# Two layers, adapter, attention and gated experts: order and waits at both ends of the attention loop

### Which function is being tuned?

```python
# layer 0: adapter chosen per batch, then top-2 low-rank experts
y = einsum('bsi,boi->bso', x, weight[adapter_ids])
w = softmax(top_k(y @ gate_w.T, 2)) spread over 8 experts
x = x + y @ base_w.T + base_b + 2 * sum_e w_e * (y @ A_e.T) @ B_e.T
# layer 1: attention over a paged cache of 512 keys and the 128 own ones
q, k, v = x @ Wq.T, x @ Wk.T, x @ Wv.T          # 32 query heads, 8 key heads of 128
q, k = rope(rmsnorm(q)), rope(rmsnorm(k))
o = softmax(q @ [k_cache, k].T * SCALE, masked) @ [v_cache, v]
y = o @ Wo.T
# layer 1: top-16 of 64 experts of rank 8
gate = softmax(top_k((y @ Wq_w.T) @ keys.T, 16)) spread over 64 experts
x = x + 2 * ((y @ A_w.T) * gate) @ B_w.T
```

### What does the change do?

At the start, the first copy of y goes ahead of a weight's high part and a sine on ScalarE, and the third batch's load goes ahead of the first attention weight chunk. At the border of layer 0 and attention, unit 0's scale factors and rotated keys are computed inside the last batch, its first scores wait for each pass's own factors, the last transposed x1 moves from `b_o` to `b_y` with its wait moved to the unit's end, and ScalarE's work is set in another order. In the last unit, the output's normalization goes ahead of the first gate and the output product waits for each pass. In the expert layer, products wait for high and low parts one by one, and the last results are split around the last gate.

```diff
-    p_x_last = b_o[:, :].rearrange("p (k n) -> p k n", k=KT)
+    p_x_last = b_y[:, :].rearrange("p (k n) -> p k n", k=KT)
...
+        load_w(2)
         load_wg(0, 0)
-        load_w(2)
...
+            if n == B - 1:
+                unit0_norms()
             wait_alone(pool, s_tick_pool, (s_wh, n + 1))
             G.tensor_tensor(wg_lo[:, bass.ds(n * CH, CH)], wg_raw[:, slot], wg_hi[:, bass.ds(n * CH, CH)].bitcast(F32),
...
                 finish(n - 1, before)
+            if after is not None:
+                after()
...
-            gates(n, None if n == 0 else 1 - slot, rotate_q if n == B - 1 else None)
+            gates(n, None if n == 0 else 1 - slot, rotate_q if n == B - 1 else None,
+                  unit0_k if n == B - 1 else None)
...
-        rotate_k()
-        finish_k()
...
             y_hi(n)
             if n == 0:
+                act.wait_ge(s_red, 1)
+                A.activation(trig[0], red[0], ACT.Sin).then_inc(s_trig, 1)
...
-            chunk_hi(n, slot)
+            if n == 1:
+                chunk_hi(0, 0)
             if n > 0:
+                chunk_hi(n, slot)
                 store_x1(n - 1)
...
+        y_copy(0)
         act.wait_ge(s_low_w, 16)
         A.activation(lg_hi, lg_raw, ACT.Copy).then_inc(s_whi, 1)
-        act.wait_ge(s_red, 1)
-        A.activation(trig[0], red[0], ACT.Sin).then_inc(s_trig, 1)
-        y_copy(0)
...
-    p_o = b_o[:, :]
+    p_o = [b_y[:, :] if n == B - 2 else b_o[:, :] for n in range(B)]
...
-            pe.wait_ge(s_ylo, n + 1)
+            pe.wait_ge(s_yhi, n + 1)
...
+                if m == 2 * KT:
+                    pe.wait_ge(s_ylo, n + 1)
...
+        def result(n, passes=(0, 1, 2)):
+            for m in passes:
+                if m == 0:
+                    pe.wait_ge(s_zhi, n + 1)
+                    if n > 0 and n != B - 2:
+                        pe.wait_ge(s_res, n if n < B - 1 else n - 1)
+                if m == 2:
+                    pe.wait_ge(s_zlo, n + 1)
+                i, j = PASSES[m]
+                for k in range(KT):
+                    mm = PE.matmul(p_o[n], zT[i][:, k], b_w[j][:, k], start=(m == 0 and k == 0), stop=(m == 2 and k == KT - 1))
+                if m == 2:
+                    mm.then_inc(s_o, 1)
...
-                if n < B - 1:
-                    turn_y(n + 1)
+                if n == B - 1:
+                    result(n - 2, (0,))
+                    turn_q(n)
+                    result(n - 2, (1,))
+                    key_scores(n)
+                    result(n - 2, (2,))
+                    turn_z(n - 1)
+                    continue
+                turn_y(n + 1)
...
+            if inside_chain is not None:
+                inside_chain()
             wait_alone(dve, s_tick_dve, (s_g, GS * n + 7), (s_e, n + 1))
...
+        def late_parts():
+            add_x1(B - 3)
+            z_lo(B - 2)
...
+                if n == B - 1:
+                    copy_scores(n)
+                    gated(n, late_parts)
+                    continue
...
+            z_lo(B - 1)
             add_x1(B - 2)
-            z_lo(B - 1)
             add_x1(B - 1)
...
+                        if first and h == 0 and m == 1:
+                            pe.wait_ge(s_klo, u + 1)
+                            pe.wait_ge(s_qkl, 2 * u + 1)
+                        if first and h == 0 and m == 2:
+                            pe.wait_ge(s_qkl, 2 * u + 2)
...
-                pe.wait_ge(s_ol, u + 1)
+                pe.wait_ge(s_oh if last else s_ol, u + 1)
...
+                    if last and m == 2 * REP:
+                        pe.wait_ge(s_ol, u + 1)
...
-                pe.wait_ge(s_klo, u + 1)
-                pe.wait_ge(s_qkl, 2 * u + 2)
-                scores(u, (0, 1))
+                if n == "first":
+                    pe.wait_ge(s_kch, u + 1)
+                    pe.wait_ge(s_qkh, 2 * u + 2)
+                else:
+                    pe.wait_ge(s_klo, u + 1)
+                    pe.wait_ge(s_qkl, 2 * u + 2)
+                scores(u, (0, 1), n == "first")
...
                 pe.wait_ge(s_vs, u + 1)
-                if rest:
-                    rest[3]()
                 pv(u, par, 0)
...
                 for k in range(1, KTILES):
                     pv(u, par, k)
+                if rest:
+                    rest[3]()
...
-                if rest:
-                    rest[2]()
-                if more:
-                    loads(u, par)
-                if n != "last":
-                    own(u + 1, 1 - par)
+                    if h == 1 and n == "first":
+                        own_kv(u + 1, 1 - par)
+                if n == "first":
+                    own_q(u + 1)
+                elif n != "last":
+                    if more:
+                        loads(u, par)
+                    own_kv(u + 1, 1 - par)
+                    own_q(u + 1)
                 for k in range(KTILES):
                     p_hi(u, k)
                     if k == 1 and rest:
+                        rest[2]()
                         rest[3]()
+                        loads(u, par)
...
+            y_hi(0)
             for h in range(REP):
...
-                if h == 0:
-                    y_hi(0)
...
             y_hi(1)
+            out_hi(u)
             exponential(0)
-            out_hi(u)
...
+            def unit0_k():
+                rotate_k(0, 0)
+                finish_k(0, 0)
...
+            out_norm(LAST)
             gated(0)
-            out_norm(LAST)
...
+            def unit0_norms():
+                pool.wait_ge(s_c, 5)
+                norms(0, 0)
+                add_q(0)
```

More of the change, by code:

```diff
@@ L294, in schedule, with gpsimd @@
             step(n, n % 2)
-    def gpsimd(pool):
+    def gpsimd(pool, unit0_norms):
         G = nc.gpsimd
@@ L331, in gpsimd, with vector @@
                 load_v(nc, pool, t, keep, 1, 1)
-    def vector(dve, rotate_q, rotate_k, finish_k):
+    def vector(dve, rotate_q, unit0_k):
         V = nc.vector
@@ L370, in tables, with gates @@
                                    scalar=(1.0 if half else -1.0), in1=other, op0=ALU.mult, op1=ALU.mult).then_inc(s_tables, 1)
-        def gates(n, before=None, between=None):
+        def gates(n, before=None, between=None, after=None):
             logits = p_lg[:, E0 * R0:NLG]
@@ L522, in step @@
                 cached_hi()
+        y_copy(0)
         act.wait_ge(s_low_w, 16)
         A.activation(lg_hi, lg_raw, ACT.Copy).then_inc(s_whi, 1)
-        act.wait_ge(s_red, 1)
-        A.activation(trig[0], red[0], ACT.Sin).then_inc(s_trig, 1)
-        y_copy(0)
         schedule(step)
         x1T_hi(B - 2)
[L532 to L536, removed]
+        return ((lambda: store_x1T(B - 2)), (lambda: low_parts(B - 1)), (lambda: store_x1(B - 1)), (lambda: x1T_hi(B - 1)),
+                (lambda: store_x1T(B - 1)))
     def tensor(pe, project_kv, project_q):
@@ L817, in z_lo, with gated @@
             V.tensor_tensor(zT[1], p_zT, zT[0].bitcast(F32), ALU.subtract).then_inc(s_zlo, 1)
-        def gated(n):
+        def gated(n, inside_chain=None):
             slot = n % 2
@@ L851, in add_x1 @@
             dve.wait_ge(s_o, n + 1)
-            V.tensor_tensor(res[n], p_o, x1[:, n], ALU.add).then_inc(s_res, 1)
+            V.tensor_tensor(res[n], p_o[n], x1[:, n], ALU.add).then_inc(s_res, 1)
         def copy_scores(n):
@@ L856, in copy_scores @@
             V.tensor_copy(sc[:, :], p_s[n % 2]).then_inc(s_g, 1)
+        def late_parts():
+            add_x1(B - 3)
+            z_lo(B - 2)
         def rest():
             for n in range(1, B):
-                if n < B - 1:
-                    y_lo(n + 1)
+                if n == B - 1:
+                    copy_scores(n)
+                    gated(n, late_parts)
+                    continue
+                y_lo(n + 1)
                 if n > 1:
@@ L1073, in turn, with scores @@
                 mm.then_inc(s_qkT, 1)
-            def scores(u, heads):
+            def scores(u, heads, first=False):
                 for h in heads:
@@ L1086, in scores, with output @@
                     mm.then_inc(s_sc, 1)
-            def output(u):
+            def output(u, last=False):
                 at = ((u // B) % 2) * WCOLS + WQ + WKV
@@ L1176, in _ @@
             inside(1)
-            output(u)
+            output(u, last=True)
             f_rest()
@@ L1182, in _, with own_kv @@
             A = nc.scalar
-            def own(u, par):
+            def own_kv(u, par):
                 act.wait_ge(s_kvp, u + 1)
@@ L1188, in own, with own_q @@
                 A.activation(junk[:, REP], b_kv[:, 0:HD], ACT.Square, accum_out=ss[:, REP:REP + 1]).then_inc(s_sq, 1)
+            def own_q(u):
                 act.wait_ge(s_qp, u + 1)
@@ L1249, in unit, with own_0 @@
                 if rest:
+                    rest[4]()
                     act.wait_ge(keep["s_stT"], 16 * B)
-            rest = first_scalar(act, lambda: cached_hi(0, 0), lambda: own(0, 0))
+            def own_0():
```

(17 more changed lines are left out.)

### What did one profiled run look like?

The page is one execution under the profiler, slowest core; times in us unless marked ns, Lnnn a source line. Parts: engine busy times, 40 slices in busy tenths (PEclk is TensorE's granted clock), DMA queues, the critical chain, the costliest instruction groups (busy, mean ns, idle before and its releaser), DMA issues.

```text
span 1258.9 us, 32443 instructions
## 1 busy us (share of the span) xinstructions
PE 1230.0 (98%) x7142; PEld 1059.9 (84%) x7142; DVE 860.6 (68%) x2202; ACT 720.3 (57%) x1952; POOL 674.3 (54%) x741
## 2 busy tenths in 40 slices
PE   7997999999999999999999999999999999999898
PEld 4776888888888888888888888888888888888786
DVE  4655676677767766776776677677667766767555
ACT  3233666656566666656666656566665656666321
POOL 1345655556565555656555565665556666555200
PEclk8998999999999999999999999999999999999999
DMA  8953343433433343333334333343443433342201
GB/s 271 327 188 114 110 112 107 115 92 105 112 105 113 105 115 105 92 112 104 112 106 114 101 96 113 104 113 107 112 111 88 111 105 112 108 111 75 84 26 42
DMA packets 216634, 143.31 MB, mean 114 GB/s; under 512 B 163859, under 2 KB 177052, under 8 KB 216612
## 3 DMA queue, kind: packets, MB, share of 16 engines
q1 hardware_dynamic: 191332, 77.31, 24.3%
q10 hardware_dynamic: 20160, 48.96, 11.1%
q0 software_dynamic: 5120, 16.78, 4.6%
HBM read 134.43 MB, written 8.53 MB: 114 GB/s over the span
## 4 chain that ended last, share of the span: by engine, by line
PE 94%; DVE 1%; DMA 1%; SPq 1%; issue 1%; ACT 1%; POOL 0%; ACTq 0%; DVEq 0%; POOLq 0%
PE b_o L1110 18%; PE bank L1084 18%; PE b_y L1097 14%; PE b_q L1062 14%; PE bank L1103 11%; PE b_kv L1051 7%; PE b_q L1072 2%; PE b_o L735 2%; PE b_kv L558 1%; PE bank L725 1%; PE b_y L547 1%; DMA adapter<-in_xT 1%; PE b_o L547 1%; PE bank L547 1%; DMA x1T_dram<-base_raw 1%
## 5 line engine op out<-in xcount | busy, mean ns | idle before, releaser
L1230 ACT ACTIVATE P<-P,nb,rstd 128x640 f32<-128x640 f32 x252 | 231.7, 920 | 326.7 <-DVE nb L1349 320.2
L1343 DVE CUSTOM_DVE_ANT_0 P<-bank,mask 128x640 f32<-128x640 f32 x256 | 211.0, 825 | 124.4 <-PE bank L1084 116.9
L1206 ACT ACTIVATE pT_hi<-bank 128x512 fp32r<-128x512 f32 x320 | 179.4, 613 | 58.9 <-PE bank L1103 58.9
L1325 DVE TENSOR_TENSOR pT_lo<-bank,pT_hi 128x512 fp32r<-128x512 f32 x320 | 201.7, 676 | 3.6 <-ACT pT_hi L1206 3.6
L1449 POOL TENSOR_TENSOR oT_lo<-oT,oT_hi 128x512 fp32r<-128x512 f32 x64 | 82.5, 1289 | 201.8 <-ACT oT_hi L1210 201.8
L1103 PEld LDWEIGHTS bank<-ident,P 128*128 128x128 f32 x1280 | 146.9, 141 | 36.5 <-ACT P L1230 18.3
L1103 PE MATMUL bank<-ident,P 128*128 128x128 f32 x1280 | 174.8, 276 | 0.8 <-ACT P L1264 0.8
L1110 PE MATMUL b_o<-pT_hi,v_hi 128*128 128x512 f32 x320 | 138.5, 433 | 4.6 <-DVE base_raw L422 4.6
L1062 PE MATMUL b_q<-wg_hi,xT 128*128 (+1 forms) x512 | 138.2, 392 | 0.0
L1110 PE MATMUL b_o<-pT_lo,v_hi 128*128 128x512 f32 x320 | 126.5, 395 | 0.0
L1110 PE MATMUL b_o<-pT_hi,v_lo 128*128 128x512 f32 x320 | 125.9, 394 | 0.0
(11 more groups left out here) (221 smaller groups left out, 2665.8 us busy)
## 6 DMA issues: line engine op xcount, KB each, us to landing
xT<-x1T_dram ACTq DMA_DIRECT2D x62, 512.0 KB, 4.2
wg_raw<-in_wg SPq DMA_DIRECT2D x71, 320.0 KB, 4.2
raw<-in_kT SPq DMA_DIRECT2D x1024, 16.0 KB
bc<-rden_dram SPq DMA_DIRECT2D x64, 256.0 KB, 3.1
mask<-mask_dram ACTq DMA_DIRECT2D x62, 160.0 KB, 4.3
adapter<-in_loraT SPq DMA_DIRECT2D x5, 1024.0 KB, 7.7
x1T_dram<-base_raw ACTq DMA_DIRECT2D x8, 512.0 KB, 4.5
adapter<-in_xT SPq DMA_DIRECT2D x8, 256.0 KB, 9.3
```

The source lines that it names most:

```text
L1206: A.activation(pT_hi[:, k % NPT], bank[(k % 4) // 2][:, 512 * (k % 2):512 * (k % 2) + 512], ACT.Copy).then_inc(s_pth, 1)
L1230: A.activation(P[:, h], P[:, h], ACT.Exp, bias=nb[:, h:h + 1], scale=rstd[:, par, h:h + 1], accum_out=den[:, h:h + 1]).then_inc(s_ex, 1)
L1325: V.tensor_tensor(pT_lo[:, k % NPT], bank[(k % 4) // 2][:, 512 * (k % 2):512 * (k % 2) + 512], pT_hi[:, k % NPT].bitcast(F32), ALU.subtrac ...
L1343: V.tensor_tensor_reduce(out=halves(P[:, h]), in0=bank[h % 2][:, :].rearrange("p (t n) -> p t n", t=2)[:, :, 0:NKEY // 2], in1=halves(mask ...
```

### How long did it take before?

| what | value |
|---|---|
| median of 3 runs | 1261.19 us (1259.86 to 1262.37) |
| the profiled execution's own time | 1260.79 us |
| its span | 1258.9 us |
| TensorE matmul busy | 1230.0 us (98%) |
| TensorE busy, 120 to 1200 us | 1074.41 of 1080 us |
| granted clock, 0 to 20 us | 0.83 |
| granted clock, 80 to 100 and 100 to 120 us | 0.96 and 0.87 |
| DMA share and rate, 20 to 40 us | 0.81, 277 GB/s |
| DMA share and rate, 40 to 60 us | 1.04, 377 GB/s |
| TensorE's wait for the third batch's input, at 27.2 us | 0.9 us |
| GpSimd's subtraction of a weight chunk ahead of unit 0's scale factors | 1.56 us |

### What was expected?

TensorE, busy 1230.0 of 1258.9 us, was taken to bound the kernel, with only the loop's two ends able to pay. Gains of 1.0 + 3.0 + 3.8 + 1.7 + 5.5 + 1.9 = 16.9 us gave 1244.3 us, range 1239.5 to 1250.0.

### What happened to the run time?

The edit saved 1.5% of the run time.

The changed kernel takes 1240.84 us (1240.12 to 1241.42, 4 runs), the kernel before 1260.53 us beside it: a ratio of 0.9851, 95% interval 0.9838 to 0.9865, or 17.0 to 20.4 us. The forecast was 1244.3, with 1239.5 to 1250.0 as its range. The profiled execution took 1241.07 us, with a span of 1239.2 us.

The account below looks back on a forecast made before the run.

Parts of the forecast that it names:

- Border: Layer 0 into unit 0: 3.0 us at the first scores, 3.8 at the first value product, 1.7 from the clock; 8.5 together.
- the clock's part: Border of layer 0 and unit 0: shorter gaps lower the clock less; 1.7 us counted of 3.4 held in two windows.
- Last unit: Normalizing before the gate saves 3.5 us, the output product's 12 matmuls at full clock 1.5, small pieces behind 0.5; 5.5 together.
- Start: Start of layer 0: y's first copy no longer waits 4.3 us, but the third batch's input comes only 1.2 sooner; 1.0 counted.
- DMA is full: Start of layer 0: DMA has no room, so the third batch's input, at 277 GB/s, limits the gain to 1.0 us.
- Tail: Expert layer's end: last gate starts about 1.1 us sooner, last product begins on high parts, 0.8; about 1.9 of 2.4.
- The feared way to slower: Loop: later loads in unit 0 make each of 62 units wait 0.35 us more, 22 us, giving 1283; slower: 0.02.

### Why the forecast held, and where it was off

The main cause is that TensorE, which bounds the kernel, no longer stands idle at the two borders of the attention loop, and no longer falls to its lower clock there. The border of layer 0 and attention gave 8.75 of the 19.7 us of span and the last unit 7.31. Done alone on the old kernel, the edits of the border shortened that stretch from 28.85 to 20.10 us and the kernel by 5.5 to 9.8 us; the edits of the last unit alone shortened theirs by 7.28 us and the kernel by 3.4 to 6.5 us.

- **Border, forecast 8.5, measured 8.75: right, the clock's part in some measure by luck.** The forecast took 3.0 us for the waits ahead of the first scores, 3.8 for the wait ahead of the first value product, and 1.7 for the clock. The first scores came 3.34 us sooner behind the last transposes, the first value product another 3.53, and 1.88 came between first scores and first transposes of P, the exponentials (0.89), and behind the first value product (0.99). These 1.88 are clock, less two new waits of 0.38 and 0.24 us that lie in the same stretches. The granted clock rose from 0.96 and 0.87 to 1.00. The forecast had read 3.4 us out of those two values and counted half, without a reason. The clock came back whole, but the 3.4 held idle time too: over TensorE's busy time, 15.81 and 15.36 of 20 us, they make 2.6 by estimate, beside 1.88 + 0.62 = 2.5 measured. With the last transposed x1 alone put back into the value product's bank, and its wait ahead of that product, 3.43 us of the border's gain are lost, although ScalarE works in the new order: the bank's wait, not the order alone, held the value product.
- **Last unit, forecast 5.5, measured 7.31: the step that missed is this term.** It was the sum of the 3.5 us wait ahead of the output product and 2.0 for the clock behind it. Both were sized well: 3.92 + 1.84. Left out was a third place: the first expert product waited 1.19 us for the low part of y, whose high part stood behind an exponential on ScalarE. Copying it ahead and letting the product start on high parts gave 1.55 us by the time from the turn of the first y to the transposes of P. The diff showed both edits; the waits of the old kernel were read only up to 130 us and from 1195 us on, and this one lies at 1174. The edits of the last unit were run together, so that the split is read from the traces.
- **Clock.** That the slow stretch behind the wait comes from the wait is shown: with 14 matmuls put into it in the old kernel, the output product still started where it did, but its 12 matmuls took 3.06 us instead of 4.21 and the four transposes behind them 0.45 instead of 0.86. The size is not fixed: behind the same 3.46 us of idle time the 12 matmuls took 4.21 us in the old kernel, the first four of them 1.18, and 5.46 with the border's edits alone, the first four 2.05. The Trainium skill, "TensorE: Matmul & The Clock Gate", Part 1, says that the number of slow matmuls at a kernel's start varies from run to run. These two traces, of kernels with the same code in that place, show the like behind a wait.
- **Start, forecast 1.0, measured 2.36: a part of it is the execution and not the change.** The forecast was that taking away the 4.3 us wait for y's first copy doesn't give 4.3, since TensorE waits for the third batch's input soon after, and that this input comes 1.2 us sooner. With the copy alone put back into its old place, the third batch still started at 24.74 us (24.71 in the changed kernel), but in an execution in which the wait for the copy was only 2.77 us; what the copy costs when it is 4.3 no run shows. With the third batch's load put back behind the weight chunk, its input came 0.9 us later and layer 0's last transposes 1.5. The pace at which SyncE issues the loads, one behind the other, weighs as much: it reached the last load of the part that is the same in all kernels at 14.5 to 14.8 us in three traces, the old kernel's among them, and at 11.9 to 12.7 in five, the changed one's among them. With the old load order the last transposes came at 92.48 to 93.38 us in the three late traces and at 91.47 and 91.92 in two early ones; with the new order, in three early ones, at 89.75 to 90.88. So at equal pace the load order gave 0.6 to 2.2 us, in line with the forecast, and the rest of the 2.36 goes with the pace. Why SyncE's issues run at another pace from one execution to the next stays open. The forecast's "DMA is full" does not hold for this stretch: its share was 0.81 there, and 0.89 at 310 GB/s in the changed kernel.
- **Tail, forecast 1.9, measured 1.65: near.** Key scores between the passes start the last gate sooner and the last products begin on high parts; the waits ahead of the last two products and of the transposes between them, 2.4 and 0.6 us, became 0.7 and 0.7 ahead of the products. No run takes it apart, and with the last unit's edits alone, which leave the last products as they were, the tail took 1.4 us more than in the old kernel.
- **The feared way to slower,** a new rhythm of the loop, did not come: the loop took 1050.17 us before and 1050.54 after.

### What carries over to other kernels?

In a kernel whose busiest engine is at 98%, read the idle time where it lies: here 29 us, nearly all ahead of a loop that had none to give and behind it, and one wait of 3.46 us there cost 1.8 us more in clock in one trace and 2.8 in another. Read the waits of every stretch that the diff touches, also the short ones, and not only the longest of the page. Where two waits follow each other closely, as those for the copy of y and for the third batch's input, ask how much of the first the second would take back: with the earlier one at 2.77 us, taking it away gained nothing here. And compare the same stretch in several executions before a gain of a microsecond or two is put down to an edit.

### What did the runs show of the hardware?

Short waits cost clock in some executions and not in others: three waits of 1.0, 0.6 and 1.4 us ahead of the last product left its 12 matmuls at 3.03 us in the old kernel, and at 4.57 us in the one with the last unit's edits alone, where the code of these products is the same.

The kernels that keep the 3.46 us wait scatter more. The old kernel took 1257.67 to 1262.37 us in four runs, the one with the border's edits alone 1249.72 to 1254.02 in four. Without that wait, the changed kernel took 1240.12 to 1241.42 in four, and the one with the last unit's edits alone 1253.51 to 1254.62 in six, though it keeps the short waits of the tail and all of the border. So the scatter goes with that one wait; that it is the clock behind it, 4.21 us in one trace and 5.46 in another, is likely but not shown run by run.
